# A graph layer on one core: batches 0 to 2 get their own order on VectorE, and the static codes move to PSUM

## What was changed

On VectorE the slots t = 0, 1 and 2, which were cases in the loop, are now written out in an order of their own. The moments of batches 8 to 11 stand in smaller pieces between the other steps, which `stats` and `mv` with two buffers allow. `codes(1)`, which stood at the end of slot 1 before `table(2)`, now stands behind `finish(2, 0)`, with `group_onehot(1)` and `group_counts(1)` behind it. Of ScalarE's `root` steps two are moved to match. On GpSimd `gather(1)` goes from the end of slot 1 to its start, and `products(2)` ahead of `split_h(3, 0)`. On TensorE `transposes(1)` and `spread_counts(1)` go from before `layer1(3, 1)` to between its hi and lo parts.

The second part is in every group. Before, L762 added 2 to the eight codes of columns 1 to 8 in place, in SBUF in bfloat16. Now `top_first` writes these eight codes as float32 into a piece of PSUM (`STAT`), and `codes` is three instructions: 1015 columns, 8 columns with `STAT`, and 1 column. PE's `class_terms` waits in addition for `static_ready`.

```diff
+        STAT = aux[:, P:P + K_TOP]
...
-                    act.wait_ge(code_ready, 2 * k)
+                    act.wait_ge(code_ready, 3 * k)
...
+                if t == 1:
+                    gather(1)
                 split_r(t + 1, 0)
+                if t == 1:
+                    products(2)
...
-                if t == 1:
-                    gather(1)
...
+                pe.wait_ge(static_ready, k + 1)
...
-                if t == 2:
-                    transposes(1)
-                    spread_counts(1)
-                layer1(t + 1, 1)
+                if t == 2:
+                    layer1(t + 1, 1, first_counts)
+                else:
+                    layer1(t + 1, 1)
...
                 nc.vector.max(best[:], fv[:, 0:N]).then_inc(dve_top, 1)
+                nc.vector.tensor_scalar(STAT, fv[:, 1:K_TOP + 1], 0.0, 6.0, ALU.is_equal, ALU.add).then_inc(static_ready, 1)
...
             def codes(k):
-                dve.wait_ge(zero_ready, 2 * k + 1)
-                nc.vector.tensor_scalar(code[:, 1:K_TOP + 1], code[:, 1:K_TOP + 1], 2.0, None,
-                                        ALU.add).then_inc(zero_ready, 1)
-                dve.wait_ge(zero_ready, 2 * k + 2)
+                dve.wait_ge(static_ready, k + 1)
+                dve.wait_ge(zero_ready, k + 1)
                 dve.wait_ge(dve_top, 5 * k + 5)
-                nc.vector.scalar_tensor_tensor(code_r[:, 0:N - 1], fv[:, 1:N], 0.0, code[:, 1:N], ALU.min,
+                nc.vector.scalar_tensor_tensor(code_r[:, K_TOP:N - 1], fv[:, K_TOP + 1:N], 0.0, code[:, K_TOP + 1:N],
+                                               ALU.min, ALU.add).then_inc(code_ready, 1)
+                nc.vector.scalar_tensor_tensor(code_r[:, 0:K_TOP], fv[:, 1:K_TOP + 1], 0.0, STAT, ALU.min,
                                                ALU.add).then_inc(code_ready, 1)
...
             moments(6)
+            spreads(7, 0)
             scales(6)
-            spreads(7, 0)
+            spreads(7, 1)
             class_terms(0)
-
-            for t in range(NB):
-                ahead = t + LEAD + 1 if t > 0 else LEAD
+            join(7)
+            spreads(8, 0)
```

More of the change, by code:

```diff
@@ L196, in build @@
         fv_copied = sem("fv_copied")
+        static_ready = sem("static_ready")
         zero_ready = sem("zero_ready")
@@ L423, in _ @@
                     root(LEAD)
+                if t == 1:
+                    root(LEAD + 2)
                 relu(t + 1, 1, 0)
@@ L433, in _ @@
                     normalise(LEAD, 1)
-                if t + LEAD + 1 < NB:
+                if t == 1:
+                    root(LEAD + 3)
+                elif t != 2 and t + LEAD + 1 < NB:
                     root(t + LEAD + 1)
@@ L515, in _ @@
                     tables((t + 1) // G)
-                products(t + 1)
+                if t != 1:
+                    products(t + 1)
                 split_r(t + 1, 1)
@@ L644, in class_terms, with first_counts @@
                 last.then_inc(v2_done, 1)
+            def first_counts():
+                transposes(1)
+                spread_counts(1)
             pe.wait_ge(small_loaded, 16)
@@ L700, in spreads @@
                 for h in range(2):
-                    last = nc.vector.bn_stats(stats[:, kf, h], xin[:, a, kf, half_of(h)])
+                    last = nc.vector.bn_stats(stats[:, b % 2, kf, h], xin[:, a, kf, half_of(h)])
                 if kf == KF - 1:
@@ L907, in _ @@
             moments(6)
+            spreads(7, 0)
             scales(6)
-            spreads(7, 0)
+            spreads(7, 1)
             class_terms(0)
-            for t in range(NB):
-                ahead = t + LEAD + 1 if t > 0 else LEAD
+            join(7)
+            spreads(8, 0)
+            table(0)
+            finish(0, 0)
+            spreads(8, 1)
+            scales(7)
+            join(8)
+            spreads(9, 0)
+            spreads(9, 1)
+            finish(0, 1)
+            scales(8)
+            join(9)
+            spreads(10, 0)
+            class_terms(1)
+            spreads(10, 1)
+            top_first(1)
+            top_next(1)
+            scales(9)
+            join(10)
+            table(1)
+            top_best(1)
+            finish(1, 0)
+            top_rows(1)
+            spreads(11, 0)
+            spreads(11, 1)
+            finish(1, 1)
+            scales(10)
+            join(11)
+            top_mark(1)
+            class_terms(2)
+            table(2)
+            finish(2, 0)
+            codes(1)
+            group_onehot(1)
+            group_counts(1)
+            group_twin(1, 0)
+            scales(11)
+            group_degrees(1)
+            group_factors(1)
+            finish(2, 1)
+            group_gathered(1)
+            group_sources(1)
+            group_twin(1, 1)
+            class_terms(3)
+            for t in range(3, NB):
+                ahead = t + LEAD + 1
                 if group_at(t, 0) is not None or t == LAST - G:
@@ L935, in _ @@
                     group_counts(group_at(t, 2))
-                if ahead < NB and t != 2:
+                if ahead < NB:
                     moments(ahead)
@@ L947, in _ @@
                 finish(t, 1)
-                if t == 0:
-                    scales(LEAD)
-                    moments(LEAD + 1)
-                if t == 1:
-                    top_mark(1)
-                if t == 2:
-                    group_sources(1)
-                    group_twin(1, 0)
-                    group_twin(1, 1)
                 if group_at(t, 0) is not None:
@@ L964, in _ @@
                     class_terms(t + 1)
-                if t == 0:
-                    top_first(1)
-                    top_next(1)
-                if t == 1:
-                    codes(1)
-                if t == 2:
-                    moments(ahead)
                 if group_at(t, 0) is not None:
@@ L977, in _ @@
                     group_gathered(group_at(t, 2))
-                if t == 0:
-                    scales(LEAD + 1)
-                elif ahead < NB:
+                if ahead < NB:
                     scales(ahead)
```

27 lines of the change are left out of this document (8 added, 19 removed).

## The computation

```python
h = jnp.maximum(_layernorm(x, axis=-1), 0.0)              # x: (32, 256, 1024), per row over the 1024 nodes
x = x + _L0_gnn_ref(h, adj, b1, adj, b2)                  # W1 = W2 = adj (256, 256)

# inside _L0_gnn_ref, for each batch
fv = x.mean(axis=1)                                       # one mean per node
sim = nf[:, :, None] * nf[:, None, :]                     # nf: fv normalised; an outer product
_, idx = jax.lax.top_k(sim, kk + 1); idx = idx[..., 1:]   # 8 neighbours of each node
adj = max(onehot(idx), its transpose), diagonal 1         # (1024, 1024) zeros and ones
h = relu(einsum(adj / deg, xr @ W1.T + b1))               # layer 1
h = einsum(adj / deg, h @ W2.T + b2)                      # layer 2
```

## Where the time went without the edit

| | us |
|---|---|
| median of three runs | 522.82 |
| the profiled execution | 521.77 |
| its span | 520.0 |
| PE busy in the span | 486.8 (94%) |
| POOL busy | 373.2 (72%) |
| DVE busy | 364.7 (70%) |
| ACT busy | 339.1 (65%) |

### Its profile

How to read it: one execution, slowest core, us unless ns; L and a number is a source line. 1 busy time by engine, 2 the same in 40 slices (tenths; PEclk the granted TensorE clock), 3 DMA queues, 4 the chain that set the end, 5 groups by cost and what they waited for, 6 DMA issues and landing times.

```text
span 520.0 us, 7282 instructions
## 1 busy us (share of the span) xinstructions
PE 486.8 (94%) x2416; PEld 333.8 (64%) x2416; DVE 364.7 (70%) x850; ACT 339.1 (65%) x692; POOL 373.2 (72%) x342
## 2 busy tenths in 40 slices
PE   1965897979999999999999999999999999999996
PEld 0243665737777577767777577767777577777774
DVE  4898798768877788768876888768876665433334
ACT  3845985645778677775778677785778655555551
POOL 0183648647777877789777877789877788778773
PEclk9995999879999999999999999999999999999999
DMA  8992285342666466662666466573634244444424
GB/s 316 322 385 83 82 286 202 153 177 81 253 242 244 163 253 243 240 234 99 248 243 243 162 253 243 206 280 110 249 139 163 81 174 161 163 162 163 161 82 161
DMA packets 27701, 102.74 MB, mean 198 GB/s; under 512 B 2064, under 2 KB 2576, under 8 KB 27664
## 3 DMA queue, kind: packets, MB, share of 16 engines
q1 hardware_dynamic: 27280, 101.23, 51.7%
q0 software_dynamic: 384, 1.05, 0.5%
HBM read 68.72 MB, written 33.55 MB: 197 GB/s over the span
## 4 chain that ended last, share of the span: by engine, by line
PE 82%; DVE 9%; ACT 3%; POOL 2%; DMA 1%; issue 1%; SPq 0%; DVEq 0%; POOLq 0%; ACTq 0%
PE ps L580 44%; PE ps L586 22%; PE aux L547 5%; PE ps L610 5%; PE aux L641 3%; DVE stats L701 3%; DMA xin<-x 1%; PE aux L569 1%; ACT hb L319 1%; POOL h_lo L443 1%; PE ps L617 1%; DVE code L762 1%; DVE res L877 1%; DVE code_r L766 1%; PE aux L556 1%
## 5 line engine op out<-in xcount | busy, mean ns | idle before, releaser
L454 POOL TENSOR_TENSOR r_lo<-r,r_hi 128x512 fp32r<-128x512 f32 x128 | 168.0, 1334 | 98.5 <-ACT r_hi L376 94.1
L443 POOL TENSOR_TENSOR h_lo<-hb,h_hi 128x512 fp32r<-128x512 f32 x128 | 167.9, 1335 | 10.7 <-ACT h_hi L339 10.7
L877 DVE SCALAR_TENSOR_TENSOR res<-ps,bias,res 128x512 f32<-128x512 f32 x128 | 90.1, 746 | 68.0 <-PE ps L617 68.0
L319 ACT ACTIVATE hb<-xin,nmean,rstd 128x1024 f32<-128x1024 f32 x64 | 79.0, 1236 | 56.0 <-DVE nmean L722 56.0
L580 PE MATMUL ps<-r_hi,w_hi 128*128 128x512 f32 x256 | 109.4, 427 | 1.9 <-ACT r_hi L368 1.9
L580 PE MATMUL ps<-r_hi,w_lo 128*128 128x512 f32 x256 | 102.6, 401 | 0.0
L580 PE MATMUL ps<-h_hi,w_hi 128*128 128x512 f32 x256 | 101.9, 398 | 0.0
L580 PE MATMUL ps<-h_hi,w_lo 128*128 128x512 f32 x256 | 101.3, 396 | 0.0
L359 ACT ACTIVATE r<-ps,beta 128x512 f32<-128x512 f32 x64 | 43.5, 685 | 61.6 <-PE ps L610 61.6
L701 DVE BATCH_NORM_STATS2 stats<-xin 128x6 f32<-128x512 f32 x128 | 79.0, 678 | 4.8 <-DMA xin<-x 4.8
L586 PE MATMUL ps<-h_lo,w_hi 128*128 128x512 f32 x256 | 73.3, 408 | 0.0
(11 more groups left out here) (86 smaller groups left out, 540.9 us busy)
## 6 DMA issues: line engine op xcount, KB each, us to landing
res<-x SPq DMA_DIRECT2D x32, 1024.0 KB, 4.9
xin<-x SPq DMA_DIRECT2D x31, 1024.0 KB, 7.2
out<-res SPq DMA_DIRECT2D x31, 1024.0 KB, 4.0
xin<-x SPq DMA_DIRECT2D x2, 512.0 KB, 3.9
out<-res SPq DMA_DIRECT2D x4, 256.0 KB, 2.1
w<-w_t SPq DMA_DIRECT2D x1, 256.0 KB, 7.6
cst<-small SPq DMA_DIRECT2D x1, 229.5 KB, 4.6
xg<-x_t,rows POOLq DMA_INDIRECT x8, 5.4
```

Of the source, the lines that this page charges most:

```text
L319: last = nc.scalar.activation(hb[:, a, kf], xin[:, b % NX, kf], ACT.Relu, bias=nmean[:, kf, e:e + 1], scale=rstd[:, kf, e:e + 1], accum_ou ...
L443: last = nc.gpsimd.tensor_tensor(h_lo[:, kf, n], hb[:, b % NH, kf, n], h_hi[:, kf, n].bitcast(F32), ALU.subtract)
L454: last = nc.gpsimd.tensor_tensor(r_lo[:, kf, n], r[:, kf, n], r_hi[:, kf, n].bitcast(F32), ALU.subtract)
L877: nc.vector.scalar_tensor_tensor(res[:, b % NR, m, n], bank[m][:], bias2[:, m:m + 1], res[:, b % NR, m, n], ALU.add, ALU.add).then_inc(out ...
```

## On the chip

Run time went down by 1.2%.

| | before | after |
|---|---|---|
| median | 522.68 (4 runs) | 516.49 (4 runs) |
| lowest to highest | 521.97 to 523.69 | 515.87 to 516.86 |
| the profiled execution | 521.77 | 516.86 |
| its span | 520.0 | 515.0 |

All times are microseconds. The ratio is 0.9882, with a 95% interval of 0.9859 to 0.9906: faster, by 6.2 us. The forecast was 515.6.

What follows compares the result with a forecast made beforehand. PE, full from 120 us on, was taken as the bound. Column sums 7.4 us earlier, less 0.2 for the clock, gave 514.6 profiled, plus 1.05 a median of 515.6 us (514.8 to 516.6; wider range 513.2 to 518.8).

Steps and rivals of the forecast that it cites:

- Group 0, static codes: Codes of group 0 on DVE: without L762 they end 1.5 us earlier, PE's counts start 0.7 us earlier.
- the static codes gain nothing: Rival in group 0: the first piece is held as L762 was; 0.8 us less gain, 516.4 us, chance 0.08.
- the sign set for being wrong there: In group 0, L779 lasting 3.9 us, against the forecast 1.2 us, would show the prediction wrong.
- Slot 0: Moments of batches 7 to 9 in DVE's idle time: the 0.58 us wait goes, column sums at 62.9, 1.05 us earlier.
- Slot 2: Terms of batch 2 start 4.06 us earlier, at 86.45; a new 2.5 us wait for the counts of group 1.
- DVE's three holds by POOL: Slot 2: the 1015 columns, 1-column piece and L793 each meet POOL's subtractions; L793 up to one, ending at 94.5.
- passed over two or three times: Slower rival in slot 2: DVE held for two to three POOL instructions each time; about 524 us, chance 0.06.
- The clock: Slot 2: a fall behind the new wait costs 0.2 us; rival, low through the column sums: 518.1 us, chance 0.18.
- the waits of 1.0 and 0.85 us: After the counts of group 1, PE waits 1.0 us for `finish(2, 1)` and 0.85 us for `class_terms(3)`.
- The sum up to 117 us: Column sums of group 2 end at 109.4 instead of 116.8: 7.4 us earlier, 7.2 with the clock's cost.
- The added L744 in later groups lies beside a PE that is always busy: Later groups: the added step costs nothing, with some 12 us of DVE free in 60.
- given back later: Rival after 120 us: PE, once earlier, is no longer the bound; 523 us, no change, chance 0.04.

Runs made afterwards that it cites:

- e1: The changed kernel with the eight static codes moved behind the 1024-column codes in `top_first`: 514.90 us, ratio 0.9843.
- e9: e4 with POOL also waiting in slot 2, ahead of `split_r(3, 0)`, for the counts of group 1: 512.37 us, ratio 0.9806.
- e4: e1 with POOL waiting, behind the first gather, for the codes of group 0: 514.50 us, ratio 0.9849.
- e11: The kernel before with only the moments of batches 7 to 11 in their new places: 515.58 us, ratio 0.9856.
- e6: The changed kernel with transposes and counts of group 1 back ahead of `layer1(3, 1)`: 518.91 us, ratio 0.993.
- e7: The changed kernel with `gather(1)` back at the end of slot 1 and `products(2)` back behind `split_h(3, 0)`: 519.51 us, ratio 0.994.
- e8: The kernel before with only `codes(1)` moved, from the end of slot 1 to behind `finish(2, 0)`: 525.89 us, ratio 1.0054.
- e5: e3 with `codes(1)` put back ahead of `table(2)`: 513.24 us, ratio 0.9834.
- e3: The changed kernel with the new order only: L762 and its waits back, no `STAT`: 515.23 us, ratio 0.9854.
- e12: e10 with POOL also waiting in slot 1, ahead of `split_h(3, 1)`, for the codes of group 1: 514.54 us, ratio 0.9837.
- e10: e5 with POOL waiting in group 0 for the codes of group 0 before `split_h(1, 1)`: 514.90 us, ratio 0.9832.

## Review

### Why the prediction was right, step by step

The sign, the places of the waits that go and the place of the new one came out; the median is 0.9 us above the forecast and inside its range. Part of this closeness is luck. The forecast put the median 1.05 us above the profiled execution, as before the change; after it, the median lies 0.37 us below. The profiled execution itself is 2.26 us above its own forecast, and the account of these is at the end of this section.

- **Group 0, static codes: wrong.** L779 at 35.15 with 1.2 us was forecast; it took 3.70. L571 came at 41.35, 40.74 net, 0.16 earlier than before, where 0.7 was forecast. The argument from the earlier trace rows compared cases that differ: behind the gather of 247.45 POOL's next subtraction came at 250.94, in group 0 two followed at once. What happened is the rival "the static codes gain nothing" (chance 0.08); the sign set for being wrong there, an L779 of 3.9 us, was met with 3.70. That the median of 516.49 is also this rival's 516.4 is chance: this step is at most 0.5 us of the error. And what the prediction weighed against itself, that the 1015 columns are no safer from POOL than L762, came true for L779 here and at 89.66. Who goes first isn't told by the starts in the profile: L779 stands at 35.86, POOL's pair at 35.98, and the pair went first.
- **Slot 0: right, and 0.7 us late.** The 0.58 us went. The column sums are at 63.59 net; 62.9 was forecast. Two things can make up these 0.7 us: the missing gain of group 0 (0.5), and a clock that rose later than before (0.53 at 54 to 56 us). e1 speaks for the clock: it lacks the gain of group 0 as well (its L571 is at 40.82 net), its clock was at 1.00 from 54 us on, and its column sums came at 62.97 net. The row after it, v_hi of batch 1, is at 73.19 net against 72.55 forecast.
- **Slot 2: right.** L626 no longer waits at 87.67. Masks and transposes are at 87.06 and 92.26 net (forecast 86.45 and 91.65), late by the same 0.6 us. L571 is at 95.01 net with a wait of 2.15 us (forecast 94.6 and 2.5). DVE's three holds by POOL fell as drawn, one subtraction each; "passed over two or three times" did not happen here. The output of batch 2 ends at 100.30 net (100.1). Two sums of the forecast are off by 0.1 us or less: the degrees and factors end at 98.8 by its own terms and not at 98.7, and `class_terms(3)` is 0.80 us late and not 0.85.
- **The clock: right here, and in part by luck.** It fell behind the wait, and it cost little: the waits of 1.0 and 0.85 us that were forecast behind it do not appear, since the slower PE used them up. In e9, where it stays up, PE waits 0.86 us for `class_terms(3)`, and it is 10.51 us from the counts to the column sums. Against this the changed kernel's 11.02 us are 0.5 us more (0.2 was forecast), and the 12.59 and 12.61 us of e1 and e4, with the same wait, 2.1 us more. The column sums took 3.64 us, at 106.03 net (105.75).
- **The sum up to 117 us: right.** 7.2 us were forecast. At batch 4 the tables are 6.46 + 0.61 = 7.07 us earlier. Most of the 0.6 us that were missing in slots 0 to 2 was made up in slot 3, where the two waits that were forecast did not come.
- **"The added L744 in later groups lies beside a PE that is always busy": wrong.** This step was put at nothing and cost 1.5 us, the largest error. The rival "given back later" is nearest to what happened, but its reason, an idle PE, isn't what the trace shows. The earlier trace rows show 60.00 of 60 us, and so does the window from 180 to 240 us after, in which both delays of the first such group lie (0.4 us together). PE's matmuls overlap in the profile (lengths of 0.40 us, starts 0.23 us apart), and a shift of 0.2 us at a table doesn't show in the sum. The cost isn't L744's own 0.15 us but the 1.1 us that L745 now loses to POOL. e1 shows it, which keeps L744's work and only moves it behind.

The account for the profiled execution: 514.6 was forecast and 516.86 measured. Of these 2.26 us, 0.61 are the late start, 0.13 the sum up to batch 4, and 1.51 what the later groups gave back (6.46 to 4.95).

What stays open: of the parts of the order, the moments alone bring as much as all (e11), and gather, counts and codes, each put back or moved alone, cost time (e6, e7, e8). Whether gather and counts in their new places help at all once the codes stand ahead of the table (e5 against e11, 513.24 against 515.58) is not settled by the intervals.

### What to carry to other kernels

Put work that nobody waits for into idle time early, before the stretch in which DVE sets the pace; moving the instruction that is named by the wait only picks the next wait. Where two engines hold each other up, as VectorE and GpSimd do here, an instruction of 0.15 us in front of a tie can cost the next one 1 us each time: compare the starts on both engines, and try holding the other engine off for the critical chain. A window that reads 100% busy doesn't say that nothing was lost in it; follow one line from batch to batch instead.

### What the runs showed of the hardware

- DVE and POOL, side by side: beside a row of subtractions these DVE instructions with SBUF operands were held by one (L783 1.18, L793 1.10 us), but right behind the first gather by two (L762 2.88, L779 3.70 us). With POOL held off the 1015 columns took 1.22 us. Why it is two there isn't shown.
- A tie is settled within 0.1 us: of the 17 ties in before, e1 and e3 with both starts within 0.02 us, DVE went first in 16 (not at the 287.56 us of e3); in the changed kernel, where POOL starts 0.04 to 0.09 us earlier, POOL did in all six.
- The same wait of PE can keep or lose the clock. In e5 it waited 1.78 us and in e12 1.82 us, and the granted clock stayed at 1.00; in e10, also after 1.82 us, it fell (the first window is of e10, the second of e12, each starting some 1.9 us behind the end of its wait):

```profile
92.00:94.00 2.00, 2.00 (x7) 1.52 (x6) 1.96 (x4) 0.69 (x1) 2.00 (x2) 0.50 0.96 393
```

```profile
90.00:92.00 2.00, 2.00 (x11) 1.59 (x10) 1.97 (x4) 0.79 (x1) 2.00 (x3) 1.00 1.01 418
```
